# The last stage's sum over four expert planes and the residual, written as three additions

### What does this kernel compute?

```python
x = x + window_attention(layernorm_over_channels(x))      # 2 x 128 x 128 x 128
t = tokens(x)                                             # M = 32768 tokens, 128 channels
# graph attention over 524288 edges + M self loops gives each token a score for each of 4 experts
scores = layernorm(agg).reshape(M, HEADS, NUM_EXPERTS).mean(1)
topk_s, topk_i = top_k(scores, 2)
w = softmax(topk_s)
out = 0
for ei in range(4):
    g = where(topk_i == ei, w, 0).sum(-1)
    out = out + g[..., None] * (gelu(x @ W1[ei] + b1[ei]) @ W2[ei] + b2[ei])
t = t + out
```

### What does the change do?

The sum over the five planes of `yo[b]`, read with a stride, is replaced: planes 0 and 1 get planes 2 and 3 added in one instruction of 1024 columns, plane 0 gets plane 1 added, and the residual plane is added into `fin[b]`. Each waits for the one before it through a new semaphore.

```diff
+        paired = sem("paired")
...
                 e.wait_ge(weighed, n + 1 + OPEN)
+                e.tensor_tensor(yo[b][:, 0:2, :], yo[b][:, 0:2, :], yo[b][:, 2:4, :], ALU.add).then_inc(paired, 1)
+                e.wait_ge(paired, n * 2 + 1 + OPEN)
+                e.tensor_tensor(yo[b][:, 0, :], yo[b][:, 0, :], yo[b][:, 1, :], ALU.add).then_inc(paired, 1)
+                e.wait_ge(paired, n * 2 + 2 + OPEN)
                 e.wait_ge(fin_saved, n - DEEP + 1 + OPEN)
-                e.tensor_reduce(fin[b][:, :], yo[b][:, :, :].rearrange("c e t -> c t e"), AX,
-                                ALU.add).then_inc(fin_ready, 1)
+                e.tensor_tensor(fin[b][:, :], yo[b][:, 0, :], yo[b][:, NE, :], ALU.add).then_inc(fin_ready, 1)
...
             for t in (biased, centered, probs_ready, chunk_step, diff_ready, edge_used, *y_evac, gate_step, gates_ready, fin_ready,
-                      gate_asks, gate_asks2, turn_asked, node_done, weighed):
+                      gate_asks, gate_asks2, turn_asked, node_done, weighed, paired):
                 e.sem_inc(t, OPEN)
```

### Where does the old version spend its time?

The page is one execution under the profiler, slowest core; times in us unless marked ns, Lnnn a source line. Parts: engine busy times, 40 slices in busy tenths (PEclk is TensorE's granted clock), DMA queues, the critical chain, the costliest instruction groups (busy, mean ns, idle before and its releaser), DMA issues.

```text
span 8970.5 us, 47299 instructions
## 1 busy us (share of the span) xinstructions
PE 3224.9 (36%) x14234; PEld 1538.7 (17%) x14234; DVE 3779.2 (42%) x3541; ACT 1782.2 (20%) x2553; POOL 5015.0 (56%) x4952
## 2 busy tenths in 40 slices
PE   3556766664122222222222222222222222200477
PEld 2334444342010000000001000000010000000122
DVE  5998888886223222322232223221111111111599
ACT  1345554442111111111111111111111111100000
POOL 0111111113777777777777777776666666675541
PEclk8778888887565666565665665656565656555555
DMA  1000000001122221212222212111111111111355
GB/s 46 23 25 29 30 31 31 23 30 51 43 57 62 56 61 49 66 48 63 52 64 54 61 49 66 48 48 29 34 29 36 33 32 32 30 21 18 118 175 174
DMA packets 284764, 455.16 MB, mean 51 GB/s; under 512 B 121214, under 2 KB 204382, under 8 KB 262366
## 3 DMA queue, kind: packets, MB, share of 16 engines
q1 hardware_dynamic: 134760, 395.02, 12.1%
q0 software_dynamic: 147648, 56.99, 6.4%
q10 hardware_dynamic: 2208, 1.05, 0.0%
HBM read 231.29 MB, written 221.42 MB: 50 GB/s over the span
## 4 chain that ended last, share of the span: by engine, by line
POOL 49%; issue 19%; another core or an unknown queue 3%; PE 3%; DVE 2%; DMA 0%; POOLq 0%; ACT 0%; DVEq 0%; ACTq 0%; SPq 0%
POOL gath L1277 49%; PE bank L1519 3%; DVE yo L1492 1%; DVE fin L1497 0%; POOL idx L1272 0%; DMA gate_rows<-gate_dram 0%; DVE s L1453 0%; POOL first L1707 0%; DVE sc L1450 0%; DVE sc L1447 0%; DVE sc L1445 0%; DVE sc L1462 0%; DVE key_b L573 0%; DVE sc L1463 0%
## 5 line engine op out<-in xcount | busy, mean ns | idle before, releaser
L1277 POOL DMA_INDIRECT gath<-node_rows,idx x4352 | 4396.1, 1010 | 1666.9 <-issue 1358.9
L1239 PE MATMUL bank<-xm,w_s 128*128 128x512 f32 x1024 | 665.1, 798 | 3241.2 <-ACT scratch_i L1256 2889.0
L1182 DVE TENSOR_SCALAR scratch_i<-bank,b_s 128x512 f32<-128x512 f32 x256 | 192.0, 750 | 3385.1 <-remote 1898.6
L1246 PE MATMUL bank<-scratch_i,w_s 128*128 128x512 f32 x1024 | 796.0, 936 | 1024.6 <-issue 656.5
L1239 PEld LDWEIGHTS bank<-xm,w_s 128*128 128x128 f32 x1024 | 248.5, 262 | 3682.9 <-ACT scratch_i L1256 3087.8
L1259 ACT ACTIVATE bank<-diff 128x256 f32<-128x256 f32 x68 | 26.3, 387 | 4272.4 <-DVE diff L1212 2140.7
L1035 POOL TENSOR_TENSOR scratch_i<-xc,dst_f 128x480 f32<-128x480 f32 x64 | 85.2, 1332 | 1303.8 <-ACT dst_f L952 1303.8
L1195 DVE TENSOR_TENSOR adst_in<-bank,gath 128x256 f32<-128x256 f32 x68 | 53.4, 785 | 1263.7 <-DMA gath<-node_rows,idx 890.8
L1246 PEld LDWEIGHTS bank<-scratch_i,w_s 128*128 128x128 f32 x1024 | 277.2, 291 | 1503.9 <-issue 1349.0
L1519 PE MATMUL bank<-gate_rows,choose 4*128 4x512 f32 x512 | 449.7, 1066 | 105.4 <-DVE yo L1492 68.7
L1256 ACT ACTIVATE scratch_i<-bank,b_s 128x512 f32<-128x512 f32 x512 | 344.7, 686 | 574.2 <-remote 252.0
(11 more groups left out here) (215 smaller groups left out, 5694.9 us busy)
## 6 DMA issues: line engine op xcount, KB each, us to landing
gath<-node_rows,idx POOLq DMA_INDIRECT x4352
y_dram<-scratch_i SPq DMA_DIRECT2D x64, 1024.0 KB
yo<-y_dram SPq DMA_DIRECT2D x64, 1024.0 KB
edge_rows<-rows SPq DMA_DIRECT2D x68, 768.0 KB
line<-moved SPq DMA_DIRECT2D x21, 2048.0 KB
moved<-line SPq DMA_DIRECT2D x20, 2048.0 KB
scratch_i<-in_x SPq DMA_DIRECT2D x64, 256.0 KB, 2.7
x_dram<-x SPq DMA_DIRECT2D x64, 256.0 KB, 2.2
```

Source lines behind the costliest of these rows:

```text
L1182: e.tensor_scalar(yt[par][:, ex, :], bank[:, 2 + b, :], b2_s[:, ex:ex + 1], None, ALU.add).then_inc(y_evac[b], 1)
L1239: e.matmul(bank[:, k % 2, :], w1_s[:, k // 2, P * (k % 2):P * (k % 2) + P], xm[par][:, :], start=True, stop=True).then_inc(up_full, 1)
L1246: m = e.matmul(bank[:, 2 + b, :], w2_s[:, ex, k, :], hid[:, 2 * ex + k, :], start=k == 0, stop=k == 1)
L1277: e.indirect_dma_start(gath[par][:, j, :], None, node_rows, bass.IndirectOffsetOnAxis(ap=idx[par][:, j:j + 1].bitcast(U32), axis=0)).then_ ...
```

### How fast was the old version?

| | value |
|---|---|
| time, median of 3 runs | 8626.14 us (8624.44 to 8636.79) |
| the profiled execution: span | 8970.5 us |
| VectorE busy over the span | 3779.2 us, 42% |
| TensorE matmuls busy over the span | 3224.9 us, 36% |
| last stage, 8363 to 8971 us: VectorE busy | 528.22 of 608 us |
| last stage: TensorE matmuls busy | 450.44 of 608 us |
| last stage: GpSimd busy | 198.59 of 608 us |
| last stage: granted TensorE clock | 0.50 |
| last stage: DMA busy share, rate | 0.49, 163 GB/s |

### What was predicted before the run?

VectorE was taken to bound the last stage only through the gates, with TensorE nearly level. Gains of 50 + 12 + 5 + 2 = 69 us, rounded up to 75, gave 8551 us, range 8515 to 8590.

### What happened to the run time?

Faster: a run takes 0.61% less time than it did.

| | before | after |
|---|---|---|
| time, median of 4 runs | 8625.78 us (8624.44 to 8636.79) | 8574.93 us (8563.73 to 8579.74) |
| ratio | | 0.9939, 95% interval 0.9925 to 0.9953 |
| profiled execution: span | 8970.5 us | 8561.9 us |
| VectorE busy over the span | 3779.2 us | 3657.8 us |

The kernel is 51 us faster. The two spans differ by 409 us, but that is not the effect: the first profile is of an execution 4% longer than any timed run of that kernel, and its last stage is longer too. Hence the first experiment, a second profile of the kernel before. The profile after is of the fastest of the four runs.

What follows compares the result with a forecast made beforehand.

Steps and rivals of the forecast that it cites:

- The direction: Whole kernel: faster by over 0.2% at 95%, within 0.2% at 4%, slower at 1%.
- the limit: Last stage: VectorE and TensorE nearly level, VectorE the limit only through the gates; 74.3 us a group against 55 of matmuls.
- the order of the gain: Whole kernel: 69 us gained in the last stage, rounded up to 75, giving 8551 us.
- The sum on VectorE: Last stage, each block: three additions, 2.7 us with semaphores, replace the 4.50 us strided sum; VectorE gets back 1.8 us.
- TensorE as the next limit: Last stage: TensorE gets no faster, so a group cannot fall below about 58 us; ceiling 14 to 16 us per group.
- the tail: End of the last stage: a shorter tail gives 2 us; TensorE sets the last group's pace, so nothing more comes there.
- the one for the gates: Each group's end: about 2 us because the last gate part still ends after TensorE has finished the block before.
- Late loads as the brake: Weighting behind the first gate part: a load landing late during GpSimd's gathers makes faster VectorE wait 4 to 8 us longer.
- the first group: First group of the last stage: 5 us gained.
- the five middle ones: Five middle groups of the last stage: 10 us gained in each, 50 together.
- the one without gathers: The last-stage group during which GpSimd gathers no rows: 12 us gained.
- The rounding up by 6 us: Whole kernel: sum of 69 us rounded up to 75, since timed runs are less disturbed than the profiled one.

### Why was the prediction right, and where it was off?

The direction, the limit and the order of the gain were right. The main cause of the outcome: VectorE set the pace of the last stage before, and TensorE does for most of it after. VectorE was relieved of 121 us, and 53 us of that became waiting for TensorE's spread gates (31.1 us of such waits before, 84.1 after), so that the stage got 62 us shorter and the kernel 51.

**The sum on VectorE: right.** The forecast was 4.50 us out and 2.7 in a block. The additions take 1.23 + 0.69 + 0.69 us, with the gaps 2.7. Over 64 blocks VectorE was relieved of 121 us.

**TensorE as the next limit: right, and the main cause of the size.** The matmuls that spread a block's gates over all partitions need 6.9 to 7.2 us a block at a granted clock of half speed (1.2 GHz), before and after. The forecast was that a group of eight blocks can't fall below about 58 us; the changed kernel's groups take 61.7 us where the gate rows are in time. Before the change a group took 71.1 us, of which VectorE waited 2.1 for TensorE; so 9.4 of the 15 us that VectorE got back in a group shortened it, and the rest became waits. In the last group, which has no gates to compute, TensorE had set the pace already and only the tail of some 2 us came, as forecast. Two runs bear it out. With half of the spreading left out the kernel before became only 18 us faster, while a group of the changed kernel fell to 56.7 us where its gate rows were in time. With a fourth addition in each block, 46.5 us more for VectorE, the changed kernel's stage grew by only 22 us.

The term that was mis-sized is the one for the gates. VectorE computes the next group's gates in three parts between blocks, and TensorE can't turn them (transpose them for the spreading) before the last part is done. 2 us a group were allowed for that; the trace shows 1.70 us ahead of block 6 and 3.20 ahead of the turn, 4.9.

**Late loads as the brake: wrong.** From a 1.89 us wait in the first profile the prediction took it that a faster VectorE would wait 4 to 8 us a group for late block loads. In a second profile of the unchanged kernel, and in those of the changed one, no weighting waits for a load. That first profile was of an execution 4% longer than the timed runs, and its groups of 74.3 to 75 us were too long by 3 to 4. That the 10 us of a middle group came out (9.4 measured where the rows were in time) is luck: the group before was read 3 us too long and the group after was put nearly 4 us too short, and a brake of 4 to 8 us that isn't there took both off again.

**The sum: 69 us, rounded up to 75; measured 51.** Between the second profile of the kernel before and the one after, the stage got 62 us shorter (566.2 to 504.1 us). By the terms of the prediction: the first group gave 8.1 us (5 forecast), the five middle ones 43.0 (50), the one without gathers 9.2 (12), the tail 1.9 (2). The middle groups fell short by one late trip: 4.9 us in that group, 9.4 to 9.7 in the other four. The rounding up by 6 us, on the ground that timed runs would be less disturbed, is the step that failed; the timed runs gained 11 us less than the profiled stage.

What the prediction did not have is the round trip of the turned gates: they are stored to DRAM and loaded back as rows before TensorE can use them, behind one block of 7 us. From the issue of the store to the first matmul that uses the rows it takes 7.3 to 8.7 us at most turns (less where no wait shows it) and 10.0 to 13.4 us at late ones, so that a late one stops TensorE for 3 to 6 us. Before the change the waits for it were at most 1.5 us, 4.4 in all, in the second profile. After it they were 7.2 us in the profile of the fastest of four runs and 25.2 us in that of the slowest of five on another chip, whose stage was longer by just as much (17.6 us). With the gates computed and turned one block earlier, so that two blocks hide the trip, the changed kernel went from 8589.1 to 8563.2 us on the same chip, and its runs lay within 2 us instead of 19; all seven stores of the gates were late in that profile, and TensorE waited for none. That late trips are also what the median execution loses (51 us on one chip, 38 on the other, against the 62 of the stage) fits these numbers but is not shown: no profile is of a median execution of the changed kernel, and spans differ by some 10 us ahead of the stage too.

**What stays open:** why a trip is late at one turn and not at the next. Late ones are found both while GpSimd gathered and at the last turns of the stage, where it gathers no more, and the block loads around a late trip are issued as around one in time: the last 2.7 us before the store of the gates, the next 5.0 us after it. In the kernel before that next load came 6.8 us after, and none of its trips was late; the changed kernel also moves 212 GB/s over a middle group in place of 184. That the closer packed loads make trips late is argued, not shown.

### What carries over to other kernels?

When two engines are nearly level, price the new period of the pipeline, not the instruction: here 121 us of VectorE's time gave 62 us of the stage and 51 of the kernel. Before building on a profile, hold its span against the timed runs; a wait that only a 4% longer execution shows is no term of the sum. And when a stage gets faster, look at its side trips (a small value through DRAM and back): here none of 21 stores was late with the old sum, one and five of seven were with the new one, and one block of 7 us was too little to hide a late trip. Hiding them behind two blocks gave 26 us, and a spread of 19 us between runs fell to 2.

### What did the runs show of the hardware?

The cost of a sum on VectorE depends on how it reads. Three rows of the kernel after, from its timeline of VectorE; the first is a reduction that reads its 512 inputs in steps of four elements, 16 bytes, the second is an addition of 512 columns, and the third is a reduction with the same output as the first that reads its inputs side by side:

```profile
8350.97 1.06 DVE L1454 TENSOR_REDUCE s<-sc 128x128 f32<-128x512 f32 x1
...
8358.82 0.69 DVE L1502 TENSOR_TENSOR fin<-yo 128x512 f32<-128x512 f32 x1
...
8365.06 0.69 DVE L1471 TENSOR_REDUCE s<-sc 128x128 f32<-128x512 f32 x1
```

The sum that was removed read in steps of 2 KB and took 4.50 us for 2560 inputs, 1.76 ns each; a reduction of adjacent inputs takes as long as an addition of as many columns. The Trainium skill, "SBUF — State Buffer", section "Door 1: The DMA port swizzle", says that SBUF is read in lines of 16 bytes and that each access that crosses to a new line pays; the trace agrees, 1.06 against 0.69 us. From the additions of 1024 and 512 columns (1.225 and 0.692 us) each adjacent column more costs 1.04 ns, by which a reduction of 2560 adjacent inputs would take 2.8 us, an estimate. So nearly all of the gain of 1.9 us a block would lie in how the planes are read, and little in the count of inputs. No run reads the planes another way to test it.

The small store of the turned gates (64 KB) was landed 1.6 us after its issue when it went out ahead of the stage, and 3.1 to 6.3 us in the stage, beside the block loads. A late trip is slow both ways: of one of 13.1 us the store took 5.6 and the way back 7.5, of one of 7.5 us in the same profile 3.5 and 4.0. The Trainium skill, "DMA: Bandwidth & Descriptors", section "Latency and other measured facts", puts the access latency of HBM at 0.2 us on average and 2 us at high load; the trace agrees in the direction, but a late store takes up to 4.7 us longer than the one ahead of the stage, more than that.
